# A two-layer transformer step with two mixtures of experts on one core: batches as the unit of work, queries and keys kept in fp32 on 32-row tiles of the array, gates and slots copied wide by DMA

## The chip, the core and the metric

The kernel runs on one core of one Trainium2 chip. TensorE (PE) multiplies, VectorE (DVE), ScalarE (ACT) and GpSimd (POOL) do elementwise work, and DMA queues issued by SyncE (SP), ACT and POOL move data. The metric is device time in microseconds (us). All arrays are float32; the input tokens are 4 batches of 256 tokens of width 128, the context is 4 batches of 64 tokens.

## The reference

Each of two layers adds an attention over the context and then a mixture of experts to x. Both read a layer-normalised x. With `ln` for the normalisation and `ctx` for the context:

```python
# attention, layers 0 and 1: 16 heads of 8
scores = (q @ k.T) * tau[b] + delta[b, key]        # 256 queries x 64 keys a head
x = x + softmax(scores / sqrt(8)) @ v @ Wo.T + bo
# experts of layer 0: 16 experts of width 64, the two with the largest sigmoid gate, and one shared
x = x + ln(x) + shared(ln(x)) + sum_top2(gate * expert_e(ln(x)))
# experts of layer 1: 8 experts of width 512; each takes the 65 tokens of a batch that score highest
g, idx = top_k(softmax(ln(x) @ router.T).T, 65)
y_e = gelu(ln(x)[idx] @ w1_e + b1_e) @ w2_e + b2_e
x = x + zeros.at[idx].add(y_e * g)
```

## The kernel before

The four batches are taken as two halves of two batches, 512 tokens or four tiles of 128 tokens each. Every engine has its own list of steps, written out by hand (`for step, *at in (...)`), and works it off in that order; semaphores tie the engines together. There is no scheduler. The names after a step are layer and half (counted together as `a`), batch, tile and PSUM bank.

**Attention.** q, k and delta have to be as exact as fp32. Before, each is cut into three bf16 parts. The parts of q are written to a DRAM scratch and read back (`q_write`, `q_read`, L344 and L351), the same for k (L330 and L339), so that 96 rows of parts and three rows for delta stand under each other for each pair of heads: `q_stack` and `k_stack`, 99 rows. `scores` (L984) multiplies them, DVE takes the maximum over the keys (`score_max`, L719) and cuts it into three bf16 parts, PE turns those. `scores_T` forms the scores again, transposed: one matmul of 99 rows (L1008) and one of 48 rows that subtracts the maximum (L1009), for each pair of heads. ACT takes the exponential (L526), `values` multiplies by v (L1020, four matmuls side by side in 32-column tiles of the array), and three more steps turn, divide, turn and project.

**Experts of layer 0.** All 16 experts are computed for all tokens. `up0` (L1082) makes two times 128 hidden rows for 512 tokens in two banks, ACT and DVE form silu times up (L559, L794, L795), POOL multiplies by the gate (`weigh0`, L453). The gate has to stand on 64 rows for each expert: `spread_weights` (L1091) does that with a selection matrix on PE, and ACT copies it out of PSUM. `down0` (L1103) runs eight chunks of 128 rows and one of 64 rows (the shared expert) for each tile.

**Experts of layer 1.** `choose_*` on DVE finds the 65 tokens of each expert by eight rounds of "maximum 8, replace 8" (L830, L831) and numbers them; `make_onehot` builds a one-hot matrix, `gather` (L1137) picks the tokens by fp32 matmuls, `up1` (L1158), ACT's gelu (L591) and `down1` (L1169) follow for each expert. POOL scales the one-hot by the score (L445), PE turns it (`turn_gated`, L1148), and `scatter` (L1189) adds the results back for each tile.

`keep_warm` (L931) multiplies zeros by zeros into a bank that nobody reads: it keeps PE occupied where it would wait.

## Time and profile before

| | before |
|---|---|
| median of 3 runs | 265.34 us (263.01 to 267.26) |
| profiled execution: span | 264.6 us |
| mean granted TensorE clock | 0.877 |
| PE / DVE / ACT / POOL busy | 231.6 / 141.3 / 90.7 / 55.7 us |
| `keep_warm` in PE's busy time | 32.4 us, 102 matmuls |
| DMA moved | 15.86 MB |

The span runs from the first to the last instruction of the profiled execution, and its own time is given only as this span; the median of the runs is 0.7 us above it. PE's busy share counts `keep_warm` and every pipelined end, so it says little about how much of PE's time is needed.

### The profile page before, as it was taken

Reading aid. Unit: us, or ns where it says so; the run is one execution under the profiler, and the core shown is the slowest. Engines: PE = TensorE matmul, PEld = TensorE weight load, DVE = VectorE, ACT = ScalarE, POOL = GpSimd, SP = SyncE. Lnnn points to the kernel's source line nnn. Section 1 sums busy time; section 2 is a strip of 40 time slices with the busy share of each in tenths; the row PEclk is TensorE's granted clock in tenths of the full one; section 3 lists DMA queues with packets and bytes.
Section 4 is the critical chain, followed back from the end, with each engine's and each line's share of the span. In section 5 each row is a group of like instructions: output and inputs, shape, how many; then the busy total and the mean of one; then the engine's idle time right before and its main releaser. Section 6 shows DMA issues by size and latency. Waiting matters only on the chain.

```text
span 264.6 us, 3681 instructions
## 1 busy us (share of the span) xinstructions
PE 231.6 (88%) x1350; PEld 145.8 (55%) x1350; DVE 141.3 (53%) x390; ACT 90.7 (34%) x194; POOL 55.7 (21%) x66
## 2 busy tenths in 40 slices
PE   8658779999899999999998799799811899999996
PEld 2623353544454355554477444543510699989996
DVE  2598044442559768337923931751499489522131
ACT  1045002424533472432410154144200287453550
POOL 5840003010112653134610300010001500130000
PEclk9775957558999999999999799875895799999999
DMA  6418777989000000000025024000000000000001
GB/s 175 140 59 179 137 162 207 186 291 394 2 2 0 1 0 1 2 1 0 0 77 104 0 74 107 0 0 2 1 0 0 0 2 1 2 0 22 11 10 42
DMA packets 8221, 15.86 MB, mean 60 GB/s; under 512 B 1964, under 2 KB 6412, under 8 KB 7372
## 3 DMA queue, kind: packets, MB, share of 16 engines
q1 hardware_dynamic: 6844, 8.69, 14.1%
q0 software_dynamic: 784, 5.87, 6.6%
q10 hardware_dynamic: 576, 1.07, 1.4%
q8 instruction: 11, 0.18, 0.3%
q14 instruction: 6, 0.05, 0.1%
HBM read 12.69 MB, written 2.89 MB: 59 GB/s over the span
## 4 chain that ended last, share of the span: by engine, by line
PE 72%; DVE 12%; DMA 7%; ACT 3%; issue 2%; SPq 1%; POOL 1%; ACTq 0%; POOLq 0%
PE ps L1082 11%; PE ps L1103 7%; PE ps L1009 6%; PE ps L1008 6%; PE ps L1169 5%; PE ps L1158 5%; PE ps L931 5%; PE ps L1020 4%; PE ps L984 3%; PE ps L1189 3%; DMA ctx_sb<-in_ctxT 3%; PE ps L1137 3%; DMA q_stack<-q_scratch 2%; DMA q_scratch<-q_parts 2%; PE ps L1031 2%
## 5 line engine op out<-in xcount | busy, mean ns | idle before, releaser
L931 PE MATMUL ps<-zeros_b 128*128 128x512 bf16 x102 | 32.4, 469 | 2.9 <-DVE negmax L719 1.9
L719 DVE TENSOR_REDUCE negmax<-ps 128x16 f32<-128x1024 f32 x16 | 19.2, 1218 | 24.6 <-PE ps L984 24.6
L526 ACT ACTIVATE probs_sb<-ps 128x512 f32<-128x512 f32 x32 | 19.0, 596 | 19.5 <-PE ps L1009 19.3
L453 POOL TENSOR_TENSOR hid<-sg,wb_sb 128x512 f32<-128x512 f32 x16 | 20.2, 1266 | 22.3 <-DVE sg L795 15.4
L591 ACT ACTIVATE wg_sb<-ps,cols_fc 128x130 f32<-128x130 f32 x64 | 18.1, 383 | 12.5 <-PE ps L1158 9.9
L931 PEld LDWEIGHTS ps<-zeros_b 128*128 128x128 bf16 x102 | 10.8, 115 | 18.6 <-issue 9.7
L1008 PE MATMUL ps<-q_stack,k_stack 99*128 99x256 bf16 x64 | 20.5, 320 | 0.6 <-ACT nmT L519 0.6
L420 POOL TENSOR_SCALAR veps<-mv 128x4 f32<-128x4 f32 x8 | 1.8, 227 | 90.0 <-DVE mv L658 90.0
L1009 PE MATMUL ps<-nmT,sel_b 48*128 48x256 bf16 x64 | 20.3, 317 | 0.0
L1103 PE MATMUL ps<-wd_sb,hid 128*128 128x128 f32 x144 | 19.4, 285 | 0.6 <-POOL hid L453 0.6
L1082 PE MATMUL ps<-xnT,wg_sb 128*128 128x512 f32 (+1 forms) x36 | 19.5, 624 | 0.4 <-DVE sg L795 0.4
L1103 PEld LDWEIGHTS ps<-wd_sb,hid 128*128 128x128 f32 x144 | 17.3, 191 | 3.9 <-issue 2.5
L794 DVE SCALAR_TENSOR_TENSOR sg<-sg,ps 128x512 f32<-128x512 f32 (+1 forms) x18 | 12.2, 680 | 13.0 <-ACT sg L559 13.0
L1082 PE MATMUL ps<-xnT,wu_sb 128*128 128x512 f32 (+1 forms) x36 | 18.4, 592 | 0.0
L559 ACT ACTIVATE sg<-ps 128x512 f32<-128x512 f32 (+1 forms) x18 | 10.7, 596 | 19.6 <-PE ps L1082 19.5
L496 ACT ACTIVATE xnT<-ps 128x512 f32<-128x512 f32 x8 | 4.8, 596 | 34.5 <-PE ps L942 34.4
L1158 PE MATMUL ps<-hid,w_sb 128*128 128x130 f32 x128 | 16.4, 277 | 0.2 <-DVE probs_sb L872 0.2
L984 PE MATMUL ps<-k_stack,q_stack 99*128 99x128 bf16 x128 | 13.1, 276 | 3.7 <-DMA q_stack<-q_scratch 2.6
L1169 PE MATMUL ps<-wg_sb,w_sb 128*128 128x130 f32 x128 | 16.2, 275 | 0.0
L1158 PEld LDWEIGHTS ps<-hid,w_sb 128*128 128x128 f32 x128 | 15.1, 191 | 0.7 <-DVE probs_sb L872 0.4
L1169 PEld LDWEIGHTS ps<-wg_sb,w_sb 128*128 128x128 f32 x128 | 15.2, 190 | 0.0
L984 PEld LDWEIGHTS ps<-k_stack,q_stack 99*128 99x128 bf16 x128 | 11.1, 128 | 7.4 <-issue 3.4
(145 smaller groups left out, 350.4 us busy)
## 6 DMA issues: line engine op xcount, KB each, us to landing
w_sb<-in_w POOLq DMA_DIRECT2D x2, 2048.0 KB, 10.7
q_scratch<-q_parts SPq DMA_DIRECT2D x12, 128.0 KB, 1.7
q_stack<-q_scratch SPq DMA_DIRECT2D x4, 384.0 KB, 4.6
q_stack<-q_scratch SPq DMA_DIRECT2D x4, 256.0 KB, 5.3
k_scratch<-k_masked SPq DMA_DIRECT2D x2, 384.0 KB, 3.9
k_stack<-k_scratch SPq DMA_DIRECT2D x2, 384.0 KB, 5.8
wg_sb<-in_wg POOLq DMA_DIRECT2D x1, 544.0 KB, 5.7
wu_sb<-in_wu POOLq DMA_DIRECT2D x1, 544.0 KB, 11.0
```

Of the source, the lines that this page charges most:

```text
L453: pool.tensor_tensor(hid0[f][:, c, :], sg[n % 2][:], wb_sb[:, c % 2, :], ALU.mult).then_inc(hid0_ready, 1)
L526: act.activation(probs[bl][:, 2 * n:2 * n + 2, :], ps[:, bank, :].rearrange("p (j s) -> p j s", j=2), ACT.Exp).then_inc(probs_ready, 1)
L591: ins = act.activation(hid1[e % 2][:, j, :], src, ACT.Gelu, bias=cols_sb[:, C_B1 + NJ * e + j:C_B1 + NJ * e + j + 1])
L719: dve.tensor_reduce(negmax[:, t, :], ps[:, bank:bank + 2, :].rearrange("p n (e k) -> p (n e) k", k=S2), AX.X, ALU.max, negate=True).then_i ...
L931: pe.matmul(ps[:, bank, :].rearrange("p (i c) -> p i c", c=P), zeros_b[:], zeros_b[:, None, :].broadcast_to([P, 4, P]), start=True, stop=True)
L984: ins = pe.matmul(ps[:, bank + j // 4, (j % 4) * P:(j % 4 + 1) * P], q_stack[h][:, j, t * P:(t + 1) * P], k_stack[l][:, j, b, :], start=Tr ...
L1008: pe.matmul(dst, k_stack[l][:, j, b, :], q_stack[h][:, j, bl * S:(bl + 1) * S], start=True, stop=False)
L1009: ins = pe.matmul(dst, sel[:, j, :], nmT[bl][:], start=False, stop=True)
L1082: ins = pe.matmul(ps[0:m, bank + k, :], w[:, e, :].rearrange("d e i -> d (e i)"), xnT[f][:], start=True, stop=True)
L1103: ins = pe.matmul(ps[:, bank, t * D:(t + 1) * D], hid0[f][0:k, c, t * P:(t + 1) * P], wd_sb[0:k, c, :], start=(c == 0), stop=(c == NC0))
L1158: ins = pe.matmul(ps[:, bank + j // 2, (j % 2) * BH * CAP:(j % 2 + 1) * BH * CAP], w1_sb[:, e, j * P:(j + 1) * P], xsel[:, e].rearrange("p ...
L1169: ins = pe.matmul(ps[:, bank, 0:BH * CAP], w2_sb[:, e, j, :], hid1[e % 2][:, j, :], start=(j == 0), stop=(j == NJ - 1))
```

## The change

Everything is rebuilt around one batch of 256 tokens as the unit, with q, k, v, attention, residual and normalisation for each batch apart.

- **Attention.** q and k stay in fp32 and in SBUF. Four heads (32 rows of q) form a row tile of the array. k is laid out as `k_blk`, in which for each of four heads only that head's 8 rows are non-zero, so one matmul of 32 rows gives the scores of four heads; four such matmuls on rows 0, 32, 64 and 96 write four banks. delta and the negated maximum come in as bf16 parts on 32 rows as well (L1062, L1097). The tau factor sits in `k_blk`, the factor 1/sqrt(8) in the exponential. No DRAM scratch for q, k and delta is left.
- **Normalisation** moves from DVE to ACT (scale and bias for each token, L531), POOL makes the bias. The first k is laid out by DVE straight from PSUM, the second by POOL.
- **Experts of layer 0.** `up0` takes 256 tokens, gate and up side by side in one bank; gate and up of the shared expert are one matmul of 128 columns. `down0` runs chunk by chunk and all nine chunks have 128 rows. The selection matmuls and their copies are gone: the gate (32x128) is written to DRAM and read back onto 64 rows for each expert by eight DMAs for each batch (L351, L360). The two best gates are found without an index.
- **Order.** Layer 1's attention of batches 0 and 1 is put between the `up0` and `down0` of batches 2 and 3.
- **Experts of layer 1.** `gather` uses three bf16 parts of ln(x) (cut by ACT and POOL, L612 and L470) and a bf16 one-hot. The scaled one-hot is not turned any more: scores and slot numbers go through DRAM onto the 65 slot rows of each expert, twelve DMAs for the scores and twelve for the slots of each half (L373, L380), and DVE compares and multiplies there (`gate_slots`, L927). `scatter` runs by groups of 104 slots over both batches, and starts as soon as the first group is there.
- The weights of both mixtures are requested at the start of the SP queue, behind x, instead of by POOL later. The output goes out in four pieces instead of eight.
- `keep_warm` shrinks from 102 matmuls to 28.

The core of the diff:

```diff
-            def q_read(a):
-                h = a % NH
-                sp.wait_ge(q_out, 16 * PARTS * (a + 1))
-                for first, n in RUNS:
-                    src = q_scratch[h, 0:n].rearrange("c (r j) n -> (c r) j n", r=PR)
-                    sp.dma_start(q_stack[h][PR * first:PR * (first + n)], src).then_inc(q_stacked[h], 16)
...
+            for b in range(B):
+                sp.wait_ge(wgtT_ready, b + 1)
+                sp.dma_start(wgt_rows[b], wgtT[b][:]).then_inc(wgt_stored, 16)
+                sp.wait_ge(wgt_stored, 16 * (b + 1))
+                if b >= 2:
+                    sp.wait_ge(hid0_ready, NC0 * (b - 1))
+
+                rows_c = wgt_rows[b].rearrange("(c e q) p -> e c (q p)", e=2, q=QT)
+                for i in range(NC0 // WC):
+                    c = slice(WC * i, WC * (i + 1))
+                    for e in range(2):
+                        sp.dma_start(wb[b % 2][I0 * e:I0 * (e + 1), c],
+                                     rows_c[e, c][None].broadcast_to([I0, WC, S])).then_inc(wb_ready[i], 16)
+
+            for f in range(NH):
...
+                sp.wait_ge(slot_ready, f + 1)
+                sp.dma_start(slot_rows[f], slot[:]).then_inc(slot_stored, 16)
+                sp.wait_ge(slot_stored, 16 * (f + 1))
+                rows_e = slot_rows[f].rearrange("(b e) s -> e b s", b=BH)
+                for e, m, k0, k1 in SLOT_ROWS:
+                    sp.dma_start(slot_wide[f][k0:k1, m], rows_e[e][None].broadcast_to([k1 - k0, BH, S])).then_inc(
+                        slot_wide_ready[f], 16)
...
+            def normalise(s, b):
+                act.wait_ge(rstd_ready[b], s + 1)
+                for q in range(QT):
+                    act.activation(xn[b][:, q, :], xs[b][:, q, :], ACT.Identity, bias=shift[b][:, q:q + 1],
+                                   scale=rstd[b][:, q:q + 1]).then_inc(xn_ready[b], 1)
...
+            def k_direct(l, bank):
+                dve.wait_ge(k_done, l + 1)
+                dve.wait_ge(ld_cols, 16)
+                dve.wait_ge(tau_ready, 1)
+                for b in range(B):
+                    src = ps[:, bank, b * S2:(b + 1) * S2][:, None, :].broadcast_to([P, HG, S2])
+                    dve.scalar_tensor_tensor(k_blk[l][:, b], src, cols_sb[:, C_BK + l:C_BK + l + 1],
+                                             tau_head[:, b, :, None].broadcast_to([P, HG, S2]), ALU.add,
+                                             ALU.mult).then_inc(k_ready[l], 1)
...
+            def gate_slots(f, m):
+
+                if m == 0:
+                    dve.wait_ge(score_wide_ready[f], 16 * len(SLOT_ROWS))
+                    dve.wait_ge(slot_wide_ready[f], 16 * len(SLOT_ROWS))
+                dve.scalar_tensor_tensor(gatedT[f][:, m], slot_wide[f][:, m], cols_sb[0:MS, C_SN + m:C_SN + m + 1],
+                                         gatedT[f][:, m], ALU.is_equal, ALU.mult).then_inc(gated_ready, 1)
...
-                for j in range(NP):
-                    ins = pe.matmul(ps[:, bank + j // 4, (j % 4) * P:(j % 4 + 1) * P],
-                                    q_stack[h][:, j, t * P:(t + 1) * P], k_stack[l][:, j, b, :], start=True, stop=True)
+            def rows_of(r):
+                return slice(RG * r, RG * (r + 1))
+
+            def scores(l, b, bank):
+
+                n = B * l + b
+                claim(range(bank, bank + NG), max_read, QT * (n + 1))
+                pe.wait_ge(q_ready, n + 1)
+                pe.wait_ge(k_ready[l], b + 1)
+                if n == 0:
+                    pe.wait_ge(delta_ready, 1)
+                    pe.wait_ge(tau_ready, 2)
+                for qt in range(QT):
+                    at = slice(qt * P, (qt + 1) * P)
+                    dst = [ps[:, bank + r, qt * HG * S2:(qt + 1) * HG * S2] for r in range(NG)]
+                    for r in range(NG):
+                        pe.matmul(dst[r], q32[b][rows_of(r), at], k_blk[l][rows_of(r), b].rearrange("p e k -> p (e k)"),
+                                  start=True, stop=False)
+                    for r in range(NG):
+                        ins = pe.matmul(dst[r], ones_rows[rows_of(r)],
+                                        dl_rows[rows_of(r), b, None, :].broadcast_to([RG, HG, S2]), start=False, stop=True)
...
+            def scores_T(l, b, bank):
+
+                n = B * l + b
+                for r in range(NG):
+                    claim([bank + r], probs_ready, NG * n + r + 1)
+                pe.wait_ge(q_ready, n + 1)
+                pe.wait_ge(k_ready[l], b + 1)
+                for i in range(2):
+                    for r in range(NG):
+                        pe.matmul(ps[:, bank + r, i * S:(i + 1) * S],
+                                  k_blk[l][rows_of(r), b, 2 * i:2 * i + 2].rearrange("p e k -> p (e k)"),
+                                  q32[b][rows_of(r)], start=(i == 0), stop=False, skip_group_check=True)
+
+            def less_max(l, b, bank):
+                n = B * l + b
+                pe.wait_ge(nmT_ready, n + 1)
                 if n == 0:
-                    pe.wait_ge(nmT_ready, BH * a + bl + 1)
+                    pe.wait_ge(head_ready, HG + 1)
                 for i in range(2):
-                    j = 2 * n + i
-                    dst = ps[:, bank, i * S:(i + 1) * S]
-                    pe.matmul(dst, k_stack[l][:, j, b, :], q_stack[h][:, j, bl * S:(bl + 1) * S], start=True, stop=False)
-                    ins = pe.matmul(dst, sel[:, j, :], nmT[bl][:], start=False, stop=True)
-                ins.then_inc(s2_done, 1)
...
-                for c in range(NC0 + 1):
-                    k = I0 if c == NC0 else P
-                    ins = pe.matmul(ps[:, bank, t * D:(t + 1) * D], hid0[f][0:k, c, t * P:(t + 1) * P], wd_sb[0:k, c, :],
-                                    start=(c == 0), stop=(c == NC0))
...
+            def down0(b, i, bank):
+
+                c = (NC0, *range(NC0))[i]
+                if i == 0:
+                    claim([bank], x_ready[b], 2)
+                    pe.wait_ge(ld_down, 32)
+                    pe.wait_ge(hid0_zero, NH)
+                    pe.wait_ge(gu_ready, (NC0 + 1) * b + 1)
+                else:
+                    pe.wait_ge(hid0_ready, NC0 * b + i)
+                for q in range(QT):
+                    ins = pe.matmul(ps[:, bank, q * D:(q + 1) * D], hid0[b // BH][:, c, b % BH, q * P:(q + 1) * P],
+                                    wd_sb[:, c, :], start=(i == 0 and q == 0), stop=(i == NC0), skip_group_check=True)
...
+            def gather(f, k, bl, bank):
+                b = BH * f + bl
+                n = 2 * BH * f + BH * k + bl + 1
+                claim([bank], xsel_ready, n)
+                pe.wait_ge(onehot_ready, n)
+                pe.wait_ge(xp_less[b], 2)
+                for i in range(3):
                     for qt in range(QT):
-                        ins = pe.matmul(ps[:, bank + k, 0:4 * CAP], xn[f][:, QT * bl + qt, :],
+                        ins = pe.matmul(ps[:, bank, 0:4 * CAP], xp[b][:, i, qt, :],
                                         onehot[f][:, qt, bl, 4 * k:4 * k + 4].rearrange("p e c -> p (e c)"),
...
+            def scatter(f, m, *banks):
+
+                if m == 0:
+                    for bl in range(BH):
+                        claim([banks[bl]], out_ready, BH * f + bl + 1)
+                pe.wait_ge(gated_ready, NM * f + m + 1)
+                pe.wait_ge(*y_turned(f, m))
+                for bl in range(BH):
+                    for q in range(QT):
+                        ins = pe.matmul(ps[:, banks[bl], q * D:(q + 1) * D], gatedT[f][:, m, bl, q * P:(q + 1) * P], y[:, m, bl, :],
+                                        start=(m + q == 0), stop=(m == NM - 1), skip_group_check=True)
+                    if m == NM - 1:
+                        ins.then_inc(batch_done, 1)
+                if m < NM - 1:
+                    ins.then_inc(scatter_done, 1)
 
```

PE from the first normalised token to the second block of scores, before. `xn` are the normalised tokens, `xnT` the same turned.

```order
L942 MATMUL ps<-cols_fc,xn 128x128 x4
L951 MATMUL ps<-xnT,wT_sb 128x512
L942 MATMUL ps<-cols_fc,xn 128x128 x4
L951 MATMUL ps<-xnT,wT_sb 128x512
L931 MATMUL ps<-zeros_b 128x512 x30
L984 MATMUL ps<-k_stack,q_stack 128x128 x16
```

The same place now.

```order
L1018 MATMUL ps<-cols_sb,xn 128x128 x2
L1031 MATMUL ps<-xsel,wT_sb 128x256
L1025 MATMUL ps<-xnT,wT_sb 128x256
L1039 MATMUL ps<-wT_sb,y_wide 128x128 x4
L1059 MATMUL ps<-k_blk,q 128x256 x4
L1062 MATMUL ps<-dl_rows,ones_rows 128x256 x4
L1059 MATMUL ps<-k_blk,q 128x256 x4
L1062 MATMUL ps<-dl_rows,ones_rows 128x256 x4
```

The 30 `keep_warm` matmuls that stood between q's projection (L951) and the scores are gone; the scores of batch 0 come right behind its own q, with the v projection of layer 1 (L1039) still ahead of them.

PE around the first scores of layer 1, before: the last `up0`, the turning of x, 11 `keep_warm`, q, all of the second half's `down0`, scores.

```order
L1082 MATMUL ps<-xnT,wg_sb 128x512
L1082 MATMUL ps<-xnT,wu_sb 128x512
L942 MATMUL ps<-cols_fc,xn 128x128 x4
L931 MATMUL ps<-zeros_b 128x512 x11
L951 MATMUL ps<-xnT,wT_sb 128x512
L1103 MATMUL ps<-wd_sb,hid 128x128 x36
L984 MATMUL ps<-k_stack,q_stack 128x128 x16
```

Now, around the transposed scores of batch 0 in layer 1 (L1086, L1097):

```order
L1086 MATMUL ps<-q,k_blk 128x256 x8
L1097 MATMUL ps<-nmT,head_rows 128x256 x8
L1171 MATMUL ps<-xnT,wg_sb 128x256
L1171 MATMUL ps<-xnT,wu_sb 128x256
L1018 MATMUL ps<-cols_sb,xn 128x128 x2
L1171 MATMUL ps<-xnT,wg_sb 128x256
L1171 MATMUL ps<-xnT,wu_sb 128x256
L1025 MATMUL ps<-xnT,wT_sb 128x256
L1171 MATMUL ps<-xnT,wg_sb 128x256
L1171 MATMUL ps<-xnT,wu_sb 128x256
L1059 MATMUL ps<-k_blk,q 128x256 x4
L1062 MATMUL ps<-dl_rows,ones_rows 128x256 x4
```

The attention of layer 1 for batch 0 and the scores of batch 1 stand between `up0` matmuls (L1171) of batch 2, where before the whole of layer 0 was closed first.

DVE behind the choice of the first half, before (L843 makes the slot numbers, L854 the one-hot):

```order
L843 TENSOR_TENSOR slot<-wb_sb 16x256
L665 TENSOR_SCALAR xn<-xs,mv,rstd 128x128 x4
L849 COPY slotT<-ps 128x32
L854 TENSOR_TENSOR hid<-cols_fc,slotT 128x2x520 x2
L803 TENSOR_REDUCE rmax<-ps 128x4
L804 TENSOR_TENSOR rdif<-ps,rmax 128x32
L811 TENSOR_REDUCE rtot<-rexp 128x4
```

Now (L903 and L918 are the same two):

```order
L903 TENSOR_TENSOR slot<-rows 16x128x2
L796 RECIPROCAL rsum<-ps 128x32
L797 TENSOR_TENSOR att_sb<-ps,rsum 128x256
L910 CAST slotT<-ps 128x32
L918 TENSOR_TENSOR hid<-iota_slot,slotT 128x2x260 x2
L796 RECIPROCAL rsum<-ps 128x32
L797 TENSOR_TENSOR att_sb<-ps,rsum 128x256
L918 TENSOR_TENSOR hid<-iota_slot,slotT 128x2x260 x2
...
L927 SCALAR_TENSOR_TENSOR gated_wide<-hid,cols_sb,gated_wide 104x512 x5
L860 TENSOR_REDUCE rmax<-ps 128x4
L861 TENSOR_TENSOR rdif<-ps,rmax 128x32
```

`gate_slots` (L927), which waits for 24 DMAs, now stands on DVE's list ahead of the whole choice of the second half.

## Rows read from the trace of the kernel before

**Rows 1.** The page, part 1: busy time and share of each engine, instructions.

```profile
PE 231.6 (88%) x1350; PEld 145.8 (55%) x1350; DVE 141.3 (53%) x390; ACT 90.7 (34%) x194; POOL 55.7 (21%) x66
```

**Rows 2.** Busy time by stretch; the first row names the columns.

```profile
core 0: us, PE busy (x) PEld busy (x) DVE busy (x) ACT busy (x) POOL busy (x), PEclk, DMA share, GB/s
12.00:34.00 22.00, 16.03 (x50) 7.03 (x49) 13.22 (x34) 6.96 (x10) 3.93 (x5) 0.73 0.56 124
46.00:56.00 10.00, 10.00 (x59) 4.72 (x58) 4.33 (x7) 3.73 (x7) 1.10 (x2) 0.50 0.92 188
84.00:104.00 20.00, 19.96 (x65) 8.80 (x65) 15.38 (x42) 10.62 (x19) 12.46 (x11) 1.00 0.00 1
186.00:205.00 19.00, 7.31 (x53) 4.32 (x52) 15.26 (x55) 2.02 (x4) 1.26 (x2) 0.77 0.00 0
209.00:230.00 21.00, 21.00 (x170) 19.97 (x169) 15.33 (x47) 14.63 (x43) 2.17 (x1) 1.00 0.01 2
```

**Rows 3.** The chain that ended last: start us, us, what; start, first scores, first up0, last residual.

```profile
1.24 7.57 DMA ctx_sb<-in_ctxT
...
18.66 0.70 ACT q_parts L503
...
21.91 5.65 DMA q_scratch<-q_parts
...
28.40 5.68 DMA q_stack<-q_scratch
...
34.13 1.05 PE ps L984 x8
...
76.92 1.86 PE ps L1082 x4
...
143.38 0.70 DVE xs L754
```

**Rows 4.** PE's instructions in order of time: start us, us, engine, line, shapes, count.

```profile
42.01 0.27 PE L1008 MATMUL ps<-q_stack,k_stack 99*128 99x256 bf16 x1 [0.56 <-ACT nmT L519]
42.22 0.28 PE L1009 MATMUL ps<-nmT,sel_b 48*128 48x256 bf16 x1
```

**Rows 5.** The chain again: PE's work by line, two records a matmul, one a turn (L1148).

```profile
66.17 1.00 PE ps L1020 x16
...
99.56 3.77 PE ps L1082 x8
...
133.71 9.64 PE ps L1103 x72
...
187.87 1.00 PE ps L1112 x8
...
208.85 3.61 PE ps L1137 x16
...
215.01 1.31 PE ps L1148 x12
...
219.21 1.79 PE ps L1158 x16
```

**Rows 6.** Groups by line: out<-in, count, busy us, mean ns, idle before.

```profile
L526 ACT ACTIVATE probs_sb<-ps 128x512 f32<-128x512 f32 x32 | 19.0, 596 | 19.5 <-PE ps L1009 19.3
...
L719 DVE TENSOR_REDUCE negmax<-ps 128x16 f32<-128x1024 f32 x16 | 19.2, 1218 | 24.6 <-PE ps L984 24.6
...
L794 DVE SCALAR_TENSOR_TENSOR sg<-sg,ps 128x512 f32<-128x512 f32 (+1 forms) x18 | 12.2, 680 | 13.0 <-ACT sg L559 13.0
...
L453 POOL TENSOR_TENSOR hid<-sg,wb_sb 128x512 f32<-128x512 f32 x16 | 20.2, 1266 | 22.3 <-DVE sg L795 15.4 <-ACT wb_sb L566 6.8
```

**Rows 7.** DMA issues on the page: KB each, median us from issue to landing.

```profile
q_stack<-q_scratch SPq DMA_DIRECT2D x4, 384.0 KB, 4.6
```

**Rows 8.** The chain: the first copy and last step of the first choice.

```profile
190.96 0.33 DVE wb_sb L823
...
203.45 0.42 DVE slot L843
```

More of the change, by code:

```diff
@@ L380, in _ @@
+            for b in range(B):
+                sp.wait_ge(out_ready, b + 1)
+                sp.dma_start(out_batch[b], xb[b][:].rearrange("p q d -> p (q d)")).then_inc(stored, 16)
+            sp.wait_ge(stored, 16 * B)
         @block.gpsimd
@@ new lines, in _, with ctx_twice, rows_copy @@
+            act.dma_start(wT_sb[:, 0, 0:2], wT[:, 0, 0:2]).then_inc(ld_wT[0], 16)
+            act.dma_start(row1, rows).then_inc(ld_rows, 16)
+            act.dma_start(wT_sb[:, 0, 2:4], wT[:, 0, 2:4]).then_inc(ld_wT[2], 16)
+            def ctx_twice():
+                act.wait_ge(ld_ctx, 16)
+                act.activation(ctx_sb, ctx_once[:, :, None, :].broadcast_to([P, B, 2, S2]), ACT.Copy).then_inc(ctx_ready, 1)
+            def rows_copy(bank):
+                act.wait_ge(rows_spread, 1)
+                act.activation(rows_sb[:], ps[:, bank, 0:R_N], ACT.Copy).then_inc(rows_ready, 1)
@@ new lines, in spread_delta, with turn_x @@
+            def spread_delta(bank):
+                claim([bank], delta_in, 1)
+                pe.wait_ge(ld_rows, 16)
+                pe.wait_ge(ones1_ready, 1)
+                pe.matmul(ps[:, bank, 0:B * S2], ones1[:], row1[:, R_N:R_N + B * S2], start=True,
+                          stop=True).then_inc(delta_spread, 1)
+            def turn_x(s, b, bank):
+                claim([bank], xnT_ready[b], s + 1)
+                if s == 0:
+                    pe.wait_ge(ld_cols, 16)
+                for q in range(QT):
+                    pe.wait_ge(xn_ready[b], QT * s + q + 1)
+                    ins = pe.transpose(ps[:, bank, q * P:(q + 1) * P], xn[b][:, q, :], ident)
+                ins.then_inc(xT_done[b], 1)
@@ L953, in project_k, with project_q @@
+            def project_q(l, b, bank):
+                claim([bank], q_ready, B * l + b + 1)
+                pe.wait_ge(xnT_ready[b], 2 * l + 1)
+                pe.wait_ge(ld_wT[l], 16)
+                pe.matmul(ps[:, bank, 0:S], wT_sb[:, l, 0, :], xnT[b][:], start=True, stop=True).then_inc(q_done, 1)
             def project_k(l, bank):
-                if l == 0:
-                    pe.wait_ge(ld_ctx, 16)
+                claim([bank], *((k32_ready, l) if l else (k_ready[0], B)))
+                pe.wait_ge(ld_ctx, 16)
@@ L1248, in host_constants @@
 def host_constants():
-    f = np.zeros((P, F_N), np.float32)
-    f[:, F_ID:F_ID + P] = np.eye(P)
-    f[:, F_SLOT:F_SLOT + CAP] = np.arange(1, CAP + 1)
-    f[:, F_E0:F_E0 + E0] = np.arange(E0)
-    f[:, F_S:F_S + S] = np.arange(S)
-    b = np.zeros((PARTS * H, NP * P), np.float32)
-    for r in range(PARTS * H):
-        j, e = divmod(r % H, 2)
-        b[r, j * P + e * S2:j * P + (e + 1) * S2] = 1
-    return f, b
+    row = np.arange(P)
+    masks = np.zeros((P, HG + 3), np.float32)
+    for e in range(HG):
+        masks[:, e] = row % RG // DK == e
+    part = row % RG
+    d = PARTS * HG
+    masks[:, HG] = -1.0 * ((part == d + 1) | (part == d + 2))
+    masks[:, HG + 1] = -1.0 * (part == d + 2)
+    masks[:, HG + 2] = (part >= d) & (part < d + PARTS)
+    parts = np.zeros((P, HG), np.float32)
+    for e in range(HG):
+        parts[(part < d) & (part % HG == e), e] = 1
+    number = np.ones((P, NM), np.float32)
+    for m in range(NM):
+        number[0:MS, m] = (m * MS + np.arange(MS)) % CAP + 1
+    slots = np.broadcast_to(np.arange(1, CAP + 1, dtype=np.float32), (P, CAP))
+    return masks, parts, number, np.ascontiguousarray(slots)
 def kernel(x, ctx_1024, condB_tau, fside_BxS2_0,
```

1421 lines of the change are left out of this document (688 added, 733 removed).

## The prediction

> **What bounds the kernel now.** I read the page first, then the busy time by stretch, then the chain, then single groups. On the page PE is busy for 231.6 us of 264.6 and nobody else for more than 141.3 [rows 1], but 32.4 us of PE's time is `keep_warm`, and the stretches differ. From 12 to 34 us DMA is busy for 0.56 of the time, and the chain shows why: part of q is ready at 19.4 us, and then two trips through DRAM of 5.7 us each stand before the first scores at 34.1 [rows 2, 3]. At 46 to 56 us (attention) PE has the slow one of its two clock levels, 1.2 of 2.4 GHz (0.50 granted) [rows 2]. At 84 to 104 us (experts of layer 0) PE is full, 19.96 us of 20 at the full clock, and truly bound by matmuls. At 186 to 205 us PE works 7.3 of 19 us while DVE works 15.3: the choice of tokens, one chain of DVE steps from 190.96 to 203.87 [rows 2, 8]. At 209 to 230 us PE is full again.
>
> So what PE really has to do is the first thing to count. Prices at the full clock, a matmul being two records for fp32: 512 columns 0.94 us (four in 3.77), 260 columns 0.45 (eight in 3.61), 130 columns 0.224 (eight in 1.79), 8 columns 0.25 (four in 1.00; nothing but its weights is left to pay for, so two weight loads of 128 columns take 0.25), a turn of 128 columns 0.11 (twelve in 1.31) [rows 5]. `down0` takes 0.268 a matmul (36 in 9.64) though it has 128 columns: its ninth chunk has 64 rows. Eight matmuls of `values`, 256 columns each, take 1.00 us: four that lie side by side cost 0.50, where one after another would be 4 x 0.43 [rows 5]. The pair of 99 and 48 rows in `scores_T` steps by 0.21 us a matmul at 42 us [rows 4], where 256 bf16 columns need a fourth of 0.43, 0.11: each change between 99 and 48 rows costs 0.10 us.
>
> **The change, part by part, on PE.**
> - `scores` and `scores_T`: before 128 bf16 matmuls of 128 columns (eight take 1.05 at 34 us, where the clock is low [rows 3]; half of that at the full one, 8 us) and 128 of 256 columns at 0.21, 27 us; together 35. Now 16+16 groups, each of four fp32 and four bf16 matmuls of 32 rows and 256 columns. No row shows row tiles. Bounds for four fp32: 0.50 as `values`, if everything overlaps; 1.72 one after another. Between them stands the weight load: `values` loads only 32 columns a matmul, these load 128, and four pairs of loads at 0.25 are 1.0 us if loads don't overlap. I take 1.0, and 0.24 for the bf16 four, between 0.11 and 0.43 by columns alone: 1.24 x 32 = 40 us. By the Trainium skill, "TensorE: Matmul & The Clock Gate", Part 3, loads for another row group overlap with running matmuls, and four row tiles of 512 columns were 3.07 times as fast; that would make a group of four about 0.56 us, an estimate from that page.
> - `up0`: 68 matmuls of 256 columns at 0.45, 31 us, for 36 at 0.94, 34. `down0`: 72 at 0.224 for 0.268, 16 for 19. Gate spreading (16 x 0.2), `turn_gated` (40 turns at 0.11) and one bf16 `gather` (48 x 0.11 for 16 x 0.45) give 3, 4 and 2 us.
> - The sum hardly moves: some 15 us less, 5 more. **The gain has to come from waits and from order**, and I sum along the path.
>
> **1. Start to first scores: 13 us** (now 34.1). The trips and the copies into parts go; what is left is x, normalisation, turn, q, copy. Before, q was there at 18.7, behind DVE's cutting of k and for 512 tokens. Half the x, no cutting: 5 to 6 us off. The context comes in once instead of twice, but `project_v` of layer 1 waits for weights that are sixth on SP's queue ahead of these scores; ctx landed at 8.8 with 256 KB [rows 3]. Bounds 11 and 18.
>
> **2. First scores to first `up0`: 23 us** (now 34.1 to 76.9 [rows 3]). Four batches: ACT has 16 exponentials of 0.596 [rows 6], 9.5 us, and as much again for copies, halves of that size; DVE two maxima of 1.22 a batch plus cutting, 13 us. Those two alone give 19 us with the first round's latency. PE at 1.24 a group, 10 us for the first batch's half and so on, adds 4.
>
> **3. First `up0` to the last `down0`: 77 us** (now 76.9 to 143.4 [rows 3], without layer 1's attention). PE's work: 31 + 16 + 2 (gates) + 3 (tail of attention) + 2 (turns) + 10 for attention of batches 0 and 1 + 5 for the dearer groups = 70. DVE has 72 silu steps at somewhat over half of 0.68 [rows 6], 29 us, and about 24 beside; POOL 32 products at half of 1.27 and 12 square roots; both fit below. The gate of batch 0: about 4 us after `up0` starts it goes out; write and read of 1 MB on 64 rows, at 384 KB in 4.6 us [rows 7] and eight issues, take 8 to 10, POOL's products 5. `down0` stands behind eleven `up0`, 10 us: PE waits 4. Three more for handing over.
>
> **4. Last `down0` to the slots of the first half: 19 us** (now 143.4 to 203.9 [rows 3, 8]). DVE is the path: two residuals and router 2.5, choice 11 (as before, one copy less), and in between two maxima of each of the batches 2 and 3, 4.9. Attention of two batches is PE's work under it, some 12 us. `keep_warm` is nearly gone here, so I expect the slow clock; DVE hides it.
>
> **5. Slots to end: 56 us** (now 60.7). Less 4.4 and 1.9 for PE, less 2.5 for the router of the second half that stood between slots and gather; plus 1 for projections in between and 3 since DVE's choice of the second half now stands behind `gate_slots`: slot write 2, twelve issues 5, landing 2, then five products 3.5, then 13 us of router and choice, against 22 us of PE work on the first half.
>
> Sum: 13 + 23 + 77 + 19 + 56 = 188, against 264.6 for the profiled execution; the median stood 0.7 above that: **189 us**.
>
> **The rivals.**
> - *Loads hide too.* Row tiles cost 0.50 and 0.11 a group. 32 groups save 20 us of PE's time, of which 4 in part 2, 5 in part 3 and 2 in part 4 are on the path, and 1 or 2 in waits: 176 us. For it speaks `values`, against it that its loads are a fourth as wide. The page on TensorE named above would have it so, since the four tiles are four row groups. Chance 0.27.
> - *Row tiles run one after another.* 1.72 + 0.43 a group, 0.9 more than I took: 3.6 us a batch and layer, 29 in all, DVE hides 3: 215 us. Nothing in the trace but `values` speaks against it. Chance 0.10.
> - *The wide copies are late.* If 1 KB pieces cost twice the row's price, the gate of batch 0 costs 8 more, each later one 1 to 2, and the slots put 8 before the second choice: 189 + 20 = 209. At 46 to 56 us DMA is 0.92 busy for 188 GB/s [rows 2], so these four megabytes alone want some 22 us of all its engines. Chance 0.11.
> - *The clock, slower than before.* 28 warming matmuls in place of 102, and attention strewn between `up0`: if 32-row groups and turns leave PE at 1.2 GHz, as at 46 to 56 us, in the expert stages too, the work of parts 3 and 5, 115 us, doubles: 189 + 115 = 304. It passes 265 once some 76 us of the full-clock work runs at half rate. Against it: stages of fp32 matmuls have 1.00 in every row. Chance 0.04.
> - The rebuilt order not doing what it says (batches waiting for each other through buffers) would show as part 2 and 3 taking as long as now, 230 us; chance 0.03. Better than 171 by other means, 0.05.
>
> **The numbers.** My forecast has 0.40. The likeliest is 189. From 171 to 214 lie the forecast, the rival of hidden loads, most of the late copies and half of the serial tiles: 0.40 + 0.26 + 0.10 + 0.05. 2 per cent of 265 is about what a measurement can tell from no change. Slower takes the clock alone; 0.04. Within 2 per cent 0.02, faster 0.94.
>
> **What would show it.** First scores at 13 us; first `up0` at 36; last `down0` at 113; slots of half one at 132. A group of four fp32 row tiles at 0.5, 1.0 or 1.7 us decides between the first three cases. PE waiting for POOL in the first `down0` by more than 4 us, or DVE idle before L927 by more than 4, is the DMA rival. A granted clock under 0.9 between 36 and 113 us is the clock rival. I am wrong in the sum if the five parts don't fit though the total does.

## The result, and the profile after

The changed kernel takes **181.16 us** (median of 4 runs, 180.03 to 186.37) against 266.18 beside it: a ratio of 0.685, 95% interval 0.678 to 0.691. The profiled execution was the longest of the four, 186.37 us for a span of 183.6, and so were those of experiments 2 and 5; medians here are of all runs, ratios and intervals of those within 1.5 per cent of the kernel's fastest.

The page of the kernel after, parts 1, 2 and 4, answers to [rows 1]: busy time of each engine, the granted clock in 40 slices, the shares of the chain that ended last.

```profile
PE 169.8 (92%) x1436; PEld 134.5 (73%) x1436; DVE 122.9 (67%) x364; ACT 101.9 (55%) x271; POOL 67.3 (37%) x154
...
PEclk9999969999999999999999999999999999999999
...
PE 65%; DVE 23%; issue 7%; ACT 2%; POOL 1%; DVEq 0%; POOLq 0%; ACTq 0%
```

PE's busy time fell by 62 us with 86 more instructions, its share rose from 88 to 92 per cent, and the clock is at nine tenths or more in 39 of 40 slices. The stretches, which answer to [rows 2] (attention before the experts, experts of layer 0, choice of the first half, experts of layer 1):

```profile
core 0: us, PE busy (x) PEld busy (x) DVE busy (x) ACT busy (x) POOL busy (x), PEclk, DMA share, GB/s
14.00:42.00 28.00, 24.68 (x295) 15.73 (x294) 17.88 (x39) 17.43 (x41) 7.55 (x17) 0.94 0.25 104
...
80.00:110.00 30.00, 29.80 (x256) 24.08 (x251) 18.77 (x52) 17.73 (x43) 18.28 (x36) 1.00 0.08 26
110.00:128.00 18.00, 13.90 (x164) 8.12 (x162) 16.23 (x45) 8.79 (x19) 4.50 (x14) 1.00 0.23 61
...
158.00:181.00 23.00, 22.97 (x202) 21.88 (x199) 6.72 (x14) 13.20 (x45) 0.00 (x0) 1.00 0.12 35
```

None of these stretches has the 0.50 of the attention of before or the 0.77 of its choice; the one low slice is at 22.9 to 27.5 us, in the first attention, with 0.63. The chain gives the landmarks (start us, us, what), as [rows 3] and [rows 8] did before:

```profile
14.50 0.64 PE ps L1059 x8
...
42.53 1.38 PE ps L1171 x6
...
109.03 0.45 PE ps L1186 x4
...
126.27 0.69 DVE rows L901
...
155.01 0.65 DVE y_wide L934
...
176.29 2.68 PE ps L1273 x24
```

| part | before | forecast | after |
|---|---|---|---|
| start to first scores | 34.1 | 13 | 14.4 |
| to first `up0` | 42.8 | 23 | 28.1 |
| to end of last `down0` | 66.4 | 77 (with attention of two batches) | 67.0 |
| to slots of the first half | 60.5 | 19 | 18.8 |
| to the end of the span | 60.7 | 56 | 55.3 |

Slots end at 203.9 before [rows 8] and at 128.3 after, where the last step (L903) starts at 127.0 behind L901 and takes 1.28. In three of the five profiles below that share this start (experiments 1, 3 and 4), the first scores stand at 10.8 to 10.9 us instead of 14.4, in the other two at 13.9 and 14.2: the start itself differs between executions.

The row tiles, on PE's timeline of the kernel after (start us, us, engine, line, operation, out<-in, rows*columns of the array, shapes, records; two records for an fp32 matmul, one for bf16). The last two lines are two of the full-height matmuls of `up0`:

```profile
14.43 0.71 PE L1059 MATMUL ps<-k_blk,q 32*128 32x256 f32 x8
14.96 0.29 PE L1062 MATMUL ps<-dl_rows,ones_rows 32*128 32x256 bf16 x4
15.07 0.61 PE L1059 MATMUL ps<-k_blk,q 32*128 32x256 f32 x8
15.51 0.29 PE L1062 MATMUL ps<-dl_rows,ones_rows 32*128 32x256 bf16 x4
...
34.57 1.15 PE L1086 MATMUL ps<-q,k_blk 32*128 32x256 f32 x16
35.54 0.40 PE L1097 MATMUL ps<-nmT,head_rows 32*128 32x256 bf16 x8
...
52.55 0.59 PE L1171 MATMUL ps<-xnT,wu_sb 128*128 128x256 f32 x2
52.98 0.59 PE L1171 MATMUL ps<-xnT,wg_sb 128*128 128x256 f32 x2
```

From start to start, four fp32 row tiles take 0.44 to 0.53 us and four bf16 ones 0.11; in `scores_T` two groups take 0.97. One fp32 matmul of 256 columns steps by 0.43 (52.55 to 52.98), so four of them, each with its own weights of 128 columns, cost what one costs, or 0.10 more.

### The profile page after: what moved, and what is told of

The parts are those of the page before. It is cut to its first block, busy times and chain, and to the rows that moved or that the text cites. A ratio compares the mean times of both kernels' runs of the same rounds, so it can differ in the third digit from the quotient of the medians.

```text
span 183.6 us, 4175 instructions
## 1 busy us (share of the span) xinstructions
PE 169.8 (92%) x1436; PEld 134.5 (73%) x1436; DVE 122.9 (67%) x364; ACT 101.9 (55%) x271; POOL 67.3 (37%) x154
## 4 chain that ended last, share of the span: by engine, by line
PE 65%; DVE 23%; issue 7%; ACT 2%; POOL 1%; DVEq 0%; POOLq 0%; ACTq 0%
PE ps L1171 13%; PE ps L1186 7%; PE ps L1240 5%; PE ps L1251 5%; PE ps L1059 4%; PE ps L1273 4%; PE ps L1086 3%; DVE rows L886 3%; DVE smax L774 3%; DVE m L885 3%; PE ps L995 3%; PE ps L1110 2%; PE ps L1025 2%; PE ps L1018 2%; PE ps L1122 2%
## 5 line engine op out<-in xcount | busy, mean ns | idle before, releaser
L774 DVE TENSOR_REDUCE smax<-ps 128x16 f32<-128x1024 f32 x16 | 18.8, 1219 | 10.5 <-PE ps L1062 10.2
L598 ACT ACTIVATE sg<-ps 128x256 f32<-128x256 f32 (+1 forms) x36 | 13.7, 382 | 16.1 <-PE ps L1171 14.6
L563 ACT ACTIVATE probs_wide<-ps 128x512 f32<-128x512 f32 x32 | 17.0, 606 | 8.9 <-PE ps L1097 8.8
L1171 PE MATMUL ps<-xnT,wg_sb 128*128 128x256 f32 x72 | 21.8, 391 | 0.0
L649 ACT ACTIVATE wg_sb<-ps,cols_sb 128x130 f32<-128x130 f32 x64 | 18.0, 377 | 2.6 <-PE ps L1240 2.0
L1171 PE MATMUL ps<-xnT,wu_sb 128*128 128x256 f32 x64 | 19.0, 379 | 0.0
L531 ACT ACTIVATE xn<-xs,shift,rstd 128x128 f32<-128x128 f32 x32 | 14.0, 484 | 5.2 <-POOL shift L440 5.2
L1240 PE MATMUL ps<-xsel,w_sb 128*128 128x130 f32 x128 | 16.4, 277 | 0.0
L1240 PEld LDWEIGHTS ps<-xsel,w_sb 128*128 128x128 f32 x128 | 15.1, 191 | 0.3 <-ACT xsel L619 0.2
L847 DVE SCALAR_TENSOR_TENSOR hid<-sg,ps 128x256 f32<-128x256 f32 x32 | 13.5, 421 | 1.1
L1171 PEld LDWEIGHTS ps<-xnT,wg_sb 128*128 128x128 f32 x72 | 11.9, 190 | 2.3 <-issue 0.8
L1171 PEld LDWEIGHTS ps<-xnT,wu_sb 128*128 128x128 f32 x64 | 12.2, 190 | 1.6
L1059 PE MATMUL ps<-k_blk,q 32*128 32x256 f32 x128 | 10.8, 424 | 0.7 <-issue 0.4
```

The lines of the kernel that those rows point to most:

```text
L531: act.activation(xn[b][:, q, :], xs[b][:, q, :], ACT.Identity, bias=shift[b][:, q:q + 1], scale=rstd[b][:, q:q + 1]).then_inc(xn_ready[b], 1)
L563: act.activation(probs[n % 2][:, 2 * r:2 * r + 2, :], ps[:, bank, :].rearrange("p (j s) -> p j s", j=2), ACT.Exp, scale=ISQ).then_inc(prob ...
L598: act.activation(sg[n % NG0][rows_in], ps[rows_in, bank, 0:S], ACT.Tanh, scale=0.5).then_inc(th0_ready, 1)
L649: ins = act.activation(hid1[e % 2][:, j, :], src, ACT.Gelu, bias=cols_sb[:, C_B1 + NJ * e + j:C_B1 + NJ * e + j + 1])
L774: dve.tensor_reduce(smax[n % 2][:, 0, qt], src, AX.X, ALU.max, negate=True).then_inc(max_read, 1)
L847: dve.scalar_tensor_tensor(hid0[b // BH][:, c, b % BH], g[:], 0.5, ps[:, bank, S:2 * S], ALU.mult, ALU.mult).then_inc(gu_ready, 1)
```

## Experiments

**1. One row group.** All row tiles read rows 0 to 31, so that none can lie beside another; the scores are then those of four heads only. The changed kernel is otherwise whole.

```diff
-pe.matmul(dst[r], q32[b][rows_of(r), at], k_blk[l][rows_of(r), b]...
+pe.matmul(dst[r], q32[b][rows_of(0), at], k_blk[l][rows_of(0), b]...
...   (L1062, L1086, L1097 in the same way)
```

> The changed kernel, but all four tiles of a group read rows 0 to 31 (q, k and bias rows of the other three are left out, the first used four times), so they share one row group of the array and cannot run side by side. In the changed kernel a group of four fp32 steps on in 0.43 to 0.53 us and one of four bf16 in 0.11. If that comes from four row groups side by side, the groups here take 1.7 and 0.43 us, 52 us more for PE over 32 groups, of which some 40 stand on the path: about 220 us (210 to 235). If the attention is bound by the maxima, the exponentials and hand-overs anyway, under 195 us. If matmuls of 32 rows are quick for another reason than side by side, 181 us.

Measured: 287.6 us (283.4 to 292.4), ratio to the kernel before 1.078 (1.064 to 1.092). The timeline and then the busy time by stretch:

```profile
10.88 1.99 PE L1059 MATMUL ps<-k_blk,q 32*128 32x256 f32 x8
12.71 0.59 PE L1062 MATMUL ps<-dl_rows,ones_rows 32*128 32x256 bf16 x4
13.15 1.02 PE L1059 MATMUL ps<-k_blk,q 32*128 32x256 f32 x4
```

```profile
27.00:50.00 23.00, 22.87 (x62) 15.77 (x63) 4.41 (x12) 2.95 (x7) 0.00 (x0) 0.50 0.00 0
50.00:94.00 44.00, 44.00 (x167) 29.88 (x166) 6.14 (x17) 8.11 (x18) 2.03 (x5) 0.50 0.00 1
```

A group of both kinds now takes 2.27 us from start to start, where it took 0.64: 1.63 more, 52 us over 32 groups at the full clock. That was the expected price, but the time is far above the expected 210 to 235; most of the other half of the 106 us is the clock, by estimate. PE is busy for 66.9 us of 67 from 27 to 94 us and has 0.50 all the while, which is 33 us more than at the full clock; from 94 to 184 us it has 0.88, some 11 more. The row tiles lying side by side are worth more than everything the change gained, and the rival of serial tiles would not have ended at 215 us but slower than before. My arithmetic had the mechanism and left out its clock. The weight loads (PEld) of a group show the mechanism by themselves; in the kernel after and then here:

```profile
14.96 0.32 PEld L1059 LDWEIGHTS ps<-k_blk,q 32*128 32x128 f32 x8
```

```profile
10.88 1.59 PEld L1059 LDWEIGHTS ps<-k_blk,q 32*128 32x128 f32 x8
```

The eight loads of a group lie within 0.32 us on four row groups and are spread over 1.59 us on one, at a median of 0.185 us a load in both kernels. On one row group a matmul still steps by only 0.46 us, so loads are nearly hidden there too; what the four row groups add is that the four matmuls, and their loads, run together.

**2. Attention of layer 1 behind the experts.** The steps of layer 1's attention for batches 0 and 1 stand behind the last `down0` on all four engines, the order of the kernel before; no operation is added or left out.

```diff
 (tensor's list, and likewise scalar's, vector's and gpsimd's)
-(scores, 1, 0, 0), (scores_T, 1, 0, 0), (values, 1, 0, ..), ...   among up0 and down0
+(scores, 1, 0, 0), (scores_T, 1, 0, 0), (values, 1, 0, ..), ...   behind (down0, 3, 8, 5)
```

> The changed kernel, but on all four engines the attention of layer 1 for batches 0 and 1 stands behind the last down0 of layer 0 instead of between up0 and down0 of batches 2 and 3. The same work on every engine. Theory that the order is worth something: two batches of attention have some 9 us of PE work but a chain of about 20 us of maxima, exponentials and hand-overs, so 10 to 14 us more, 191 to 196 us. Rival, that only the sum of PE's work counts: 181 to 184 us.

Measured: 218.75 us (213.1 to 223.7, without an interval), 37 us more than the changed kernel by the medians and 33 by the lowest times (213.1 and 180.0). Busy time by stretch:

```profile
96.00:103.00 7.00, 7.00 (x65) 7.00 (x65) 2.41 (x8) 1.15 (x3) 3.87 (x8) 1.00 0.00 0
110.00:130.00 20.00, 14.64 (x114) 8.27 (x118) 3.14 (x4) 7.28 (x16) 1.13 (x5) 0.50 0.00 1
130.00:150.00 20.00, 12.97 (x69) 8.41 (x59) 4.85 (x18) 7.80 (x19) 7.16 (x17) 0.50 0.00 1
```

From the first `up0` to the last `down0` it takes 60 us where the changed kernel takes 67, so two batches of attention cost 7 us among the experts. From there to the slots it takes 63 us instead of 19: the same work costs 44 behind them. No engine is full from 110 to 150 (PE 27.6 of 40 us busy, at half its clock); it is a chain of short steps on four engines. I had expected 10 to 14 us; the order is worth 33 to 37, and the low clock that comes with it is part of that, which this run doesn't take apart.

**3. No spread gates.** The gates of layer 0 are set to one by a fill, and the write and the eight reads of each batch fall away.

```diff
-                sp.dma_start(wgt_rows[b], wgtT[b][:]).then_inc(wgt_stored, 16)
-                        sp.dma_start(wb[b % 2][I0 * e:I0 * (e + 1), c], ...)
+                    link(pool.memset(wb[i], 1.0))
```

> The changed kernel without the copies of the gates through DRAM: the wide gates are ones set by POOL once, 36 DMAs and their waits are left out. Theory, read from the trace (DVE is without a gap from 47 to 60 us and PE hardly waits for POOL): no more than 1 us gained, 180 to 181.5. The rival of the prediction, that wide copies are late: 4 us or more gained, 177 or less.

Measured: 181.92 us (180.8 to 186.5), ratio 0.688 (0.681 to 0.695), against 181.16 and 0.685. The 32 reads and 4 writes of the gates, with all of their waits, cost nothing that can be measured. The copies of scores and slots are still there, so their price is not tested by this.

**4. A shorter choice.** Four of the rounds (`choose_round` 4 to 7) are left out in each half, so that fewer tokens are chosen; 3.7 us less on DVE in each.

```diff
-(choose_round, 0, 4), (choose_round, 0, 5), (choose_round, 0, 6), (choose_round, 0, 7),
-(choose_round, 1, 4), (choose_round, 1, 5), (choose_round, 1, 6), (choose_round, 1, 7),
```

> The changed kernel with four rounds of the choice instead of eight (rounds 4 to 7 left out in both halves, so 33 tokens an expert are chosen and numbered, the rest of the work keeps its size). A round is 0.92 us. If the choice is on the path in both halves, 7.4 us less: 173 to 174.5. If it is only in the first and PE's work on the first half hides the second: 177 to 178. If neither is: 181.

Measured: 184.93 us (183.1 to 187.7), ratio 0.695 (0.687 to 0.703): no gain, though I had called this chain the path, and the three cases of the expectation had nothing above 181. DVE's timeline shows the slots of the first half earlier, PE's what the first `gather` (L1333 here) stands behind:

```profile
118.97 1.28 DVE L903 TENSOR_TENSOR slot<-rows 16x256 bf16<-16x256 f32 x1
```

```profile
124.62 0.63 PE L1229 MATMUL ps<-cols_sb,att_u 128*128 128x128 f32 x4 [0.34 <-ACT att_u L571]
125.08 0.38 PE L1238 MATMUL ps<-cols_sb,att_sb 128*128 128x128 f32 x2
125.34 0.83 PE L1333 MATMUL ps<-hid 128*128 128x260 bf16 x6
```

The slots are there 15.0 us behind `down0` instead of 18.8, but `gather` starts at 125.3, 5 us behind them, where it was 1.4 in the kernel after: on PE's list it stands behind the attention of batches 2 and 3, whose chain (max, exponential, values, turns) is just as long as the choice: from the last `down0` to `gather` it takes 20.1 us here and 20.4 in the profile of experiment 3, which has all eight rounds and the same start. In the second half the slots come at the same time in these two (the slot step at 150.93, `gather` at 154.6), because the list has copies that wait for `turn_y` between the rounds; their spans are 180.5 and 180.4 us. The waits of DVE, summed (for whom, times, longest), in this kernel and then in the kernel after:

```profile
DVE y_wide L934 <- PE ps L1368: 11.9, 5, 7.2
```

```profile
DVE smax L774 <- PE ps L1062: 10.2, 4, 5.2
DVE y_wide L934 <- PE ps L1261: 8.9, 3, 7.4
...
DVE probs_wide L927 <- DMA hid<-slot_rows: 4.4, 1, 4.4
...
DVE gated_wide L927 <- DMA hid<-slot_rows: 2.4, 1, 2.4
```

What the rounds gave up, the copy behind PE took: 8.9 us of waiting became 11.9.

**5. Less warming after.** The 19 `keep_warm` matmuls behind the first nine are left out.

```diff
-                for _ in range(n):
+                for _ in range(n if n == 9 else 0):
```

> The changed kernel with the 19 warming matmuls behind the first nine left out. Rival of the prediction (the clock): attention with little to do falls to the low clock, 5 us or more longer. Theory from the trace (granted clock 0.99, and PE has work of its own nearly everywhere): within 2 us of 181, since the warming stands only in gaps of 1 to 2 us.

Measured: 192.5 us (184.4 to 197.3), ratio 0.705 (0.678 to 0.731), 11 us more by the medians and 5 by the ratios, where I expected at most 2. That is the rival's case, 5 us or more, but the intervals of the two ratios overlap, so the size is uncertain, and the profile (a span of 195.5 us for 183.6) shows it at its largest. The stretch from 116 to 127 us in the kernel after and in this one:

```profile
116.00:127.00 11.00, 8.30 (x116) 4.68 (x108) 10.05 (x30) 5.54 (x13) 0.92 (x4) 1.00 0.37 100
```

```profile
116.00:127.00 11.00, 8.36 (x80) 4.75 (x81) 8.69 (x27) 3.38 (x8) 0.93 (x4) 0.50 0.33 100
```

Until the last `down0` (109.5 in both) the kernels agree; then the clock is 0.50 in this stretch, PE does 80 instructions where it did 116, the first slots come at 129.7 instead of 128.3, the first `gather` at 133.9 instead of 129.7 and that of the second half at 167.9 instead of 157.7.

**6. Less warming before.** The same edit in the kernel before: the warming behind the first twelve is left out.

> The kernel before without its warming matmuls behind the first twelve. In the changed kernel the 19 warming matmuls behind the first nine were worth some 10 us. If warming is worth more where TensorE is less busy, this one loses 10 us or more against 266 us, with a granted clock below 0.80 over the span; if in the kernel before the clock is low in the attention anyway (0.50 in 46-56 us), there is little to lose there and the time stays within 5 us of 266.

Measured: 266.43 us (265.0 to 267.7), ratio 1.011 (1.002 to 1.020), clock 0.812 over the span. The first `up0` is 4 us earlier, at 72.9, the last `down0` and the slots 2, and the end of the span 0.7. So 90 warming matmuls, most of the 32 us of PE's work, were worth some 3 us by the ratio (0.2 to 2.0 per cent), and 19 in the changed kernel 5 to 11: the expected "little to lose" case.

**7. The max without the change of shape, in the kernel before.** `sel_b` and `nmT` get 99 rows, the new ones zero, so that both matmuls of a pair have the same shape.

```diff
-        sel_b = sb("sel_b", [PARTS * H, NP * P], BF16)
+        sel_b = sb("sel_b", [KROWS, NP * P], BF16)
-        nmT = [sb(f"nmT{i}", [PARTS * H, S], BF16) for i in range(BH)]
+        nmT = [sb(f"nmT{i}", [KROWS, S], BF16) for i in range(BH)]
```

> The kernel before, with the matmul that subtracts the maximum widened from 48 rows to 99 by rows of zeros, so that both matmuls of a pair use the whole array; same result. If the pair's step of 0.21 us a matmul is the change between the two shapes, it falls to 0.11 and 13 us of PE's time go; the exponential (0.6 us for four matmuls) is next, so 4 to 8 us of it are seen: 257 to 262 us. If the step has another cause: unchanged steps and 265 us.

Measured: 242.91 us (240.4 to 244.6), ratio 0.914 (0.889 to 0.940). PE's timeline, against [rows 4], and the stretch of [rows 2] at 46 us:

```profile
41.84 0.27 PE L1012 MATMUL ps<-q_stack,k_stack 99*128 99x256 bf16 x1 [0.56 <-ACT nmT L521]
41.95 0.27 PE L1013 MATMUL ps<-nmT,sel_b 99*128 99x256 bf16 x1
42.05 0.27 PE L1012 MATMUL ps<-q_stack,k_stack 99*128 99x256 bf16 x1
```

```profile
46.00:56.00 10.00, 9.66 (x109) 6.33 (x107) 6.05 (x15) 6.49 (x14) 1.11 (x2) 1.00 0.88 194
```

A matmul steps by 0.105 us instead of 0.21, as the prediction had worked it out of [rows 4]. Both kernels have a granted clock of 1.00 from 42 to 43 us, so the step is not the clock's; where the kernel before has 0.50, at 45 us, the same pair steps by 0.33. 128 steps save 13 us at the full clock; 23 came, where I expected 4 to 8, and the clock is the likely rest: the stretch from 46 to 56 us has 1.00 for 0.50, with 109 matmuls begun in it for 59. The first `up0` is at 64.0 for 76.8, and the stretch from the last `down0` to the slots is 51 us for 61. More rows of zeros made the matmuls cheaper. By the Trainium skill, "TensorEngine Tiling (Array Packing)", Key Properties, a change of tiling mode drains the array; the trace agrees in so far as each change costs 0.10 us here.

**8. The ninth chunk of `down0` too**, from 64 to 128 rows, beside the edit of 7.

```diff
-                    k = I0 if c == NC0 else P
+                    k = P
```

> As the last, and the ninth chunk of down0 widened from 64 rows to 128 by zeros. A tile's nine matmuls then take 2.0 instead of 2.4 us if the change of shape costs; 16 tiles... eight in all 3 us, on the path: 2 to 3 us under the last kernel. If 0.268 a matmul has another cause, the same time as the last kernel.

Measured: 244.82 us (241.8 to 248.3), ratio 0.920 (0.894 to 0.946), the same as 7 and not the expected 2 to 3 us less. The chain shows the term itself, against the 9.64 of [rows 5], and the timeline a part of where it went:

```profile
118.86 8.28 PE ps L1112 x72
```

```profile
186.88 6.31 PE L1146 MATMUL ps<-hid,xn 128*128 128x260 f32 x16
```

0.268 us a matmul became 0.230, 1.4 us in these four tiles. In the profiles the last `down0` ends 3.4 us earlier than in 7 (127.1 for 130.5). All of it is lost before the slots, which come at 181.2 for 181.4, and the runs don't show by what; then the first `gather`, 3.61 in 7, took 6.2 here, at a clock of 0.62 from 186 to 194 us.

**9. No way through DRAM, in the kernel before.** The writes and reads of q, k and delta fall away and the stacks hold zeros. In a first version two of VectorE's fills stood ahead of the first max.

```diff
-            k_write(0)
-            q_write(0, 0)
-            k_read(0)
...
+            def fake(i):
+                dve.memset(q_stack[i][:], 0.0).then_inc(fake_ready, 1)
+                dve.memset(k_stack[i][:], 0.0).then_inc(fake_ready, 1)
```

> The kernel before without the trips of q, k and delta through DRAM: the stacks hold zeros set by DVE, the scores of a block wait only for its last part of q; the cutting of q and k into parts stays, 31 DMAs and the 30 warming matmuls ahead of the first scores are left out, the weights of the experts come when q of layer 0 is there. Theory: the trips were the wait at the start, 34.1 down to about 21 us for the first scores, and 2 to 4 us in layer 1: 246 to 252 us. Rival, that the time only moves to the maxima and the slow clock behind: above 258 us.

Measured: 262.42 us (259.9 to 264.6), ratio 0.988 (0.961 to 1.015). The two fills stand for 4 us on VectorE's list ahead of the first max (1.76 us each and the gaps), so it says little. The second version has them at the start, and eight warming matmuls:

> The kernel before without the transfers of keys, row sums and queries through DRAM; the stacks hold zeros, all of them set by VectorE at the very start, where it has nothing else, and eight warming matmuls are kept ahead of the first scores. If the way through DRAM is worth what the chain of the kernel before puts there (from q_parts at 18.7 us to the last stack at 34.1 us), the first scores start at 20 to 24 us, the first max follows within 2 us, the first up0 moves from 76.8 us to 64 to 68 us, and the time falls to 252 to 257 us. If the attention behind it is limited by its own chain of engines, so that an early start of the first batch is lost again before up0, the first up0 stays at 72 us or later and the time at 260 us or more.

Measured: 260.82 us (256.7 to 261.2) beside 264.13 for the kernel before, without an interval. The first scores start at 25.6 instead of 34.1, a little later than expected, and the first `up0` at 64.7 instead of 76.8, as expected. Yet the time is the rival's (260 or more) and not the expected 252 to 257, with the end only 6 us earlier in the profiles. The busy time by stretch and the chain show where it went back:

```profile
186.00:205.00 19.00, 9.92 (x30) 7.45 (x31) 12.09 (x41) 1.49 (x4) 4.93 (x3) 0.50 0.00 0
```

```profile
199.96 6.46 PE ps L1116 x16
```

Last `down0` to slots takes 62.9 us instead of 60.5, and slots to end 64.4 instead of 60.7, 2.9 of it this one `gather`, which had 3.61 [rows 5].

**10. Both 7 and 9**, in the kernel before.

> As b_trips_clean, and the matmul that subtracts the max widened from 48 to 99 rows by zeros, as in b_wide_max (242.9 us, which took 23 us off). If the two act on different stretches, the gains add: 242.9 less what b_trips_clean gains, 228 to 235 us when that is 8 to 14 us. If both only remove the same slow clock of the attention, the sum is smaller: 238 us or more.

Measured: 235.63 us (234.0 to 238.5), ratio 0.892 (0.884 to 0.899). The first `up0` is at 54.6, 22 us earlier, of 12 and 13 alone: nearly added. At the end it is 28 us less, and still 54 above the changed kernel. The 28 are the most that the kernel before could have had by this without a rebuilt order, since the stacks hold zeros here and a whole kernel would have to fill them in some other way.

## Why the prediction was right or wrong

The sum came within 8 us of the median (4 of the profiled span) and the range held it, but part 2 was 5 us too short and part 3 ten too long, and two causes were wrong. The errors of parts 2 and 3 cancel in part, so that the total fits this well is in part luck. The sum of part 3 is also one off in itself: its terms give 69 where I wrote 70.

- **Counting PE's work.** All prices taken from rows of before held: 256 columns 0.43, `down0` 0.224 a matmul (eight in 1.79), the change of shape 0.10 (experiment 7). **The row tiles did not.** I took 1.0 + 0.24 for a group, since loads were supposed not to overlap; it is 0.44 to 0.53 + 0.11, with the eight loads of a group in 0.32 us. The rival *loads hide too* was right on this step, with 0.50 + 0.11; of the 13 us that it put between itself and the forecast, the median has 8. By the Trainium skill, "TensorE: Matmul & The Clock Gate", Part 3, loads for another row group overlap with running matmuls; the trace agrees, with 0.44 to 0.53 us for the estimate of 0.56 from that page.
- **Part 1**, 13: measured 14.4, and 10.8 to 10.9 in three other profiles. The trips and the cutting went as said.
- **Part 2**, 23: measured 28, though the tiles were cheaper. I had added DVE and ACT to 19 us and let PE add 4. The scores of batch 2 stand on PE's list behind `less_max` of batch 0, and the max waits for them. Of the 10.2 us in four waits (`smax`, above), the first 5.2 are the start:

```profile
15.84 2.36 DVE L774 TENSOR_REDUCE smax<-ps 128x16 f32<-128x1024 f32 x2 [5.18 <-PE ps L1062]
...
27.75 2.35 DVE L774 TENSOR_REDUCE smax<-ps 128x16 f32<-128x1024 f32 x2 [2.98 <-PE ps L1062]
```

In the chain of this part PE has 16.3 of the 28 us, DVE 6.1. The low clock of 22.9 to 27.5 us does not explain the 28: the profile of experiment 3 has 1.00 there, 12.3 us of PE and 10.8 of DVE in the chain, and takes 28.0 as well. The step that failed is PE's "adds 4": the engines take turns, and PE's share is three to four times that.
- **Part 3**, 77: measured 67. The cheaper tiles are 5 us, 8 groups at some 0.6. PE's wait of 4 us for the gate of batch 0 did not come: experiment 3 gives the whole of the gates' way at nothing. For the gates the rival *wide copies late* falls with it. Its other sign, DVE idle before L927 by more than 4 us, did come in the second half (4.4 us), but PE was busy for 22.97 of 23 us from 158 to 181 us, and the rival's price of 20 us is nowhere.
- **Part 4**, 19: measured 19, for half of the reason. The choice is one of two chains of the same length; the other is the attention of batches 2 and 3, which I put "under it" (experiment 4). The slow clock that I expected here did not come, and experiment 5 shows why that matters: "DVE hides it" was wrong: in its profile the slow clock puts the slots 1.5 us later, but the first `gather` 4 us, and that of the second half 6 more.
- **Part 5**, 56: measured 55. The wait of the first half's `gate_slots` is there, 2.4 us for an expected 3 (the 4.4 are the second half's), but the rounds behind it are not the path; the copies between them wait for `turn_y` (experiment 4).
- **The clock.** Of the rival *slower than before* I had the wrong carrier. Its test, under 0.9 between 36 and 113 us, came out at 1.00. What the prediction missed is that part of the price of before was the clock: PE at 1.2 GHz instead of 2.4 stands in every difference of experiments 1, 2, 5 and 7, by my estimates as some 44 of 106 us in 1, up to 10 of 23 in 7, and nearly all of 5. "Warming is nearly gone" I read as a loss; it had been worth next to nothing before (experiment 6), where the attention had the slow clock anyway.
- **Where the 85 us came from**, by what the runs show: 28 for no DRAM trips and no change of shape (experiment 10), 33 to 37 for attention between the experts (experiment 2). They overlap: some 10 of the 28 lie in the attention of layer 1, which experiment 2 moves. So 20 to 34 remain for half-sized first batches, cheaper `down0`, gates and turns, and the last part; no run here takes them apart, and that stays open. The row tiles are the condition for all of it (experiment 1).

## What to carry to other kernels

Price small matmuls by whether they can lie side by side in the array: four fp32 tiles on different rows, weights and all, cost what one does, and the changes between 99 and 48 rows cost 0.10 us each. Work that is a chain over four engines should stand between matmuls that fill PE, where two batches of attention cost 7 us instead of 44. Count the clock as a term of a change on PE, and ask of every chain that is called the path whether another of the same length stands beside it.
